# A graph layer on one core: turns of five short steps in place of four long ones

## The chip, the cores and the metric

The kernel runs on one core of a Trainium2 chip. Its time is the device time of one execution in microseconds (us), given as the median of several runs. The engines are PE (matrix multiply, with weight loads shown as PEld), DVE (vector), ACT (scalar), POOL (GpSimd) and SP, which here only issues DMAs. Each works through its own instructions in order and waits on semaphores for the others.

## What is computed

```python
h   = relu(layernorm(x))                          # x: 6250 x 128
m_x = edge_weight[:, None] * h[dst]               # 206250 edges, sorted by dst
m_e = edge_weight[:, None] * edge_attr_32         # 32 attributes an edge
agg = concat(segment_sum(m_x, src), segment_sum(m_e, src))
out = x + agg @ W + b                             # W: 160 x 128
```

The edges lie sorted by `dst`, so neighbours in the list gather from a narrow window of rows of `h`. Their targets `src` are spread over all nodes: 49 blocks (`NT`), an edge's block being `src` modulo 49, with up to 128 nodes in each.

## The kernel before

A head normalizes `x`, multiplies `h` by the first 128 rows of `W` into `g_rows` in HBM and finds the first `dst` of each part of the edge list. Then the edges are worked off in turns. There are two ways for an edge, and each turn does some of both.

*Scattered edges.* A group is `CH` = 8 chunks of 128 edges, one group a step. DVE makes one-hot rows `X_s` (`make_X`, 64 wide) and a matrix `S_s` of equal targets (`make_S`), ACT scales `X_s` by the edge weights (`scale`), PE sums edges of the same target (`sum_same`) and multiplies by the window of `g_rows` (`messages`), each in batches of up to three chunks (`BATCHES`), with ACT copying between (`copy_Ms`, `copy_rows`). DVE makes the indices (`make_index`: `later`, then `index`), and POOL adds the 128 rows of each chunk to one of three tables in HBM by an indirect DMA (L659), in turn over the tables. A scatter waits until the one before it into the same table has landed. `rows` has as many slots as a turn has steps, and `copy_rows` waits on `sent`, which is counted up with a group's last scatter.

*Routed edges.* `PE_CH` = 20 chunks a turn are ranked and put into places by matmuls. A turn ahead, `places`, `make_H`, the counting matmuls (`count_before`), `pick` and `make_pos` find an edge's block and its rank among the edges of that block in the same step. `make_OH` (L816) writes a one-hot row of `NT * CAP` + 1 columns for each edge of a chunk; `route` (L1048) multiplies the chunk's payload by it into `R_ps`, summed over the `RC` = 5 chunks of a step, so that 640 edges share `CAP` = 31 places a block. ACT copies the places to `SL` (`keep_slots`). A turn later `back` turns them around, a part of the blocks a step (`HIS`), `copy_T` brings them to SBUF, `make_D` makes masks of the source rows and `make_LW` of the target rows, `window_sum` (L1070) and `window_out` (L1080) multiply them, three or four blocks at a time (`HB`, 13 groups a turn), with `copy_Mr` between, and `add_O` (L838) adds the result to `xb_sb`.

A rank beyond the places, or a window too narrow, makes `all_passes` run everything again. In the profile it runs once.

The order on each engine is written out by hand in its `turn`, step by step; `one_pass` runs turns 0 and 1, a loop of 13 iterations with two turns each, turns 28 to 30, and `drain` for the last blocks. SP loads each scattered group one turn ahead, when `make_index` has freed its slot. After the turns the three tables are loaded, added to `xb_sb` and stored.

Of the kernel before, what the change touches and what calls it, by code (L numbers as in the profile page):

```python
# [5 lines left out]
ALU = mybir.AluOpType  # L6
ACT = mybir.ActivationFunctionType
AX = mybir.AxisListType
# [8 lines left out]
STEPS = 4  # L17
CH = 8
GROUP = CH * P
WIN_S = 64  # L20
BATCHES = [(0, 3), (3, 3), (6, 2)]
# [4 lines left out]
CAP = 31  # L26
# [3 lines left out]
EVEN = 112  # L30


def gnn_kernel(nc, x, src, dst, edge_attr, edge_weight, W, b, out):
# [6 lines left out]
    TURNS = 31  # L40
    S_EDGES = E - TURNS * PE_EDGES
    NG = TURNS * STEPS
    E0 = TURNS * PE_EDGES
    PAD = NG * GROUP - S_EDGES
# [18 lines left out]
    assert F == P and D == 32 and FULL_P == P - 1 and 0 <= PAD < GROUP and 4 * TURNS <= P and NG <= P  # L63
# [5 lines left out]
    ends_dram = nc.dram_tensor("ends_of_parts", (2, 2, NG), I32).ap()  # L69

    ctx = ExitStack()
    with ctx:
# [53 lines left out]

        dst_r = sb("dst_r", [NG, PE_EDGES // 4], I32)
        dst_s = sb("dst_s", [NG, GROUP], I32)
        ends = sb("ends", [NG, 2, 2], I32)
        ends_bc = sb("ends_bc", [P, 2, 2, NG], I32)  # L130
# [20 lines left out]
        src_g = ea_s[0:NG].rearrange("p s k d -> p (s k d)").bitcast(I32)  # L151
        src_by_chunk = src_bc[0:NG, 3, :].rearrange("p (k j) -> p k j", k=CH)
        wide_i = src_bc[:, 0:2, :].rearrange("p s c -> p (s c)").bitcast(I32)[:, 0:OHW]
# [3 lines left out]
        M_s = sb("M_s", [P, 2, 3, P], F32)  # L157
# [21 lines left out]
        OH = sb("OH", [P, OH_RING, OHW], BF16)  # L179
        SL = area_h[:].bitcast(BF16)[:, 0:2 * NT * SLOTS].rearrange("p (s h c) -> p s h c", s=2, h=NT)  # L180
# [103 lines left out]
        table_of = [c % TABLES for c in range(STEPS * CH)]  # L284

        def count(r, c=STEPS * CH):
            return table_of[:c].count(r)

        LAST = TURNS
        finals = [*((s, TURNS * 80) for s in edges_in), *((s, TURNS * 16) for s in window_in),  # L290
                  (redges_in[0], 64 * 16), (redges_in[1], 64 * 15), (rwindow_in[0], 16 * 16), (rwindow_in[1], 16 * 15),
                  (q_set, NG), (X_set, NG), (XW_set, NG), (S_set, NG), (Ms_ready, 3 * NG), (Ms_set, 3 * NG), (Y_ready, 3 * NG),
                  (rows_set, 3 * NG), (later_set, NG), (index_set, NG), (sent, NG), (slot_taken, NG + 2 * (TURNS - 2)),
                  *((s, TURNS) for s in (u_set, lo_set, block_set, H_set, second_set, pay_set, rank_set, rel_set, far_set, pos_set)),
                  (first_set, TURNS), (rest_set, TURNS), (cum_ready, 2 * TURNS), (picked_set, 2 * TURNS),
                  (OH_set, PE_CH * TURNS), (R_ready, PE_CH * TURNS), (SL_set, STEPS * TURNS),
                  (T_ready, STEPS * (TURNS + 1)), (T_set, STEPS * (TURNS + 1)),
                  *((s, NB * (TURNS + 1)) for s in (LW_set, Mr_ready, Mr_set, O_ready, O_added))]

# [29 lines left out]
        def routed(n, par):  # L329

            return 1 - par

# [14 lines left out]
        acc_in = [area_h, area_g, area_x]  # L347
# [5 lines left out]
        def _(sp):  # L353
# [43 lines left out]
            for a in range(2):  # L397
                for r in range(2):
                    sp.dma_start(ends_dram[a, r, :].unsqueeze(1), ends[:, a, r:r + 1]).then_inc(ends_out, 16)
# [4 lines left out]
            sp.dma_start(src_dram.rearrange("(g c) -> g c", c=GROUP), src_by_chunk.rearrange("g k j -> g (k j)")).then_inc(by_chunk_out, 16)  # L404
# [775 lines left out]
```

## Time and profile before

| | us |
|---|---|
| median of 3 runs | 2261.21 (2254.92 to 2268.23) |
| the profiled execution | 2252.51 |
| its span, first to last instruction | 2250.4 |

All durations below come from the profiled execution. An engine's busy share is its busy time over the span; a row of the timeline gives start, duration and what was done, with the idle time ahead of it and what ended it in brackets.

### The profile page before, as it was taken

The page shows a single profiled execution, that of the slowest core. Times are in us where ns is not written, and L with a number is a line of the kernel's source. Part 1 is how long each engine was busy: PE and PEld are TensorE (multiplying, and loading weights), DVE is VectorE, ACT ScalarE, POOL GpSimd, SP SyncE. Part 2 cuts the span into 40 slices and gives each one's busy share as a digit, 9 for nine tenths or more (in the row PEclk, how much of TensorE's full clock was granted, in tenths as well). Part 3 has the DMA queues.
Part 4 walks back from the last instruction along what each step waited for, and adds up shares of the span by engine and source line. Part 5 has one row for each costly group of instructions (what it writes and reads, how often), then busy time and mean ns, then how long its engine had stood idle before and what let it go on. Part 6 is the DMA issues. An engine that isn't in the chain of part 4 may idle for free.

```text
span 2250.4 us, 48081 instructions
## 1 busy us (share of the span) xinstructions
PE 1849.4 (82%) x14192; PEld 1615.8 (72%) x14192; DVE 1774.5 (79%) x4080; ACT 1054.9 (47%) x2545; POOL 1706.6 (76%) x1017
## 2 busy tenths in 40 slices
PE   2588889878899888989989898988989899888760
PEld 2477778767778777777777777777777787777650
DVE  5577788878798787878978787987879888887534
ACT  2454454545455454545545454544545455544310
POOL 3188888888788888878888887888887888878820
PEclk7799999989899999989999999998999999999765
DMA  8555555455545555554555555455555545554316
GB/s 230 186 96 82 77 76 84 75 78 89 78 72 89 79 89 82 79 87 72 91 79 81 88 78 90 70 89 81 78 88 80 92 71 88 77 85 57 33 11 230
DMA packets 274237, 199.02 MB, mean 88 GB/s; under 512 B 92635, under 2 KB 245922, under 8 KB 273424
## 3 DMA queue, kind: packets, MB, share of 16 engines
q0 software_dynamic: 142848, 64.45, 31.7%
q1 hardware_dynamic: 129342, 126.25, 19.4%
q10 hardware_dynamic: 1744, 4.60, 0.7%
q8 instruction: 150, 2.46, 0.5%
q14 instruction: 153, 1.25, 0.2%
HBM read 114.17 MB, written 81.64 MB: 87 GB/s over the span
## 4 chain that ended last, share of the span: by engine, by line
PE 42%; issue 15%; DVE 15%; DMA 11%; POOL 9%; ACT 2%; DVEq 1%; SPq 1%; POOLq 0%; ACTq 0%
PE Mr_ps L1070 12%; PE Or_ps L1080 11%; DMA table<-area_g,index 10%; POOL table L659 9%; PE R_ps L1048 7%; DVE area_x L830 6%; PE Ms_ps L1014 5%; PE Ys_ps L1024 5%; DVE area_x L821 4%; PE TC_ps L1061 3%; DVE OH L816 2%; DVE xb_sb L975 1%; DVE xb_sb L838 1%; ACT X_s L502 1%; ACT area_h L533 1%
## 5 line engine op out<-in xcount | busy, mean ns | idle before, releaser
L659 POOL DMA_INDIRECT table<-area_g,index x992 | 1685.4, 1699 | 438.6 <-issue 248.9
L1070 PE MATMUL Mr_ps<-area_x 124*128 124x128 f32 x3038 | 441.6, 288 | 125.3 <-DVE area_x L830 124.2
L838 DVE TENSOR_TENSOR xb_sb<-xb_sb,Or_ps 128x512 f32<-128x512 f32 (+1 forms) x403 | 262.4, 651 | 344.2 <-PE Or_ps L1080 343.1
L549 ACT COPY area_x<-Mr_ps 128x512 f32<-128x512 f32 (+1 forms) x403 | 226.3, 561 | 628.8 <-PE Mr_ps L1070 625.2
L1048 PE MATMUL R_ps<-OH,pay 128*101 128x512 bf16 x1860 | 517.6, 388 | 3.7 <-DVE OH L816 2.2
L1070 PEld LDWEIGHTS Mr_ps<-area_x 124*128 124x128 f32 x3038 | 382.8, 196 | 174.6 <-DVE area_x L830 170.3
L1080 PE MATMUL Or_ps<-G_r,area_x 128*128 128x128 f32 x3038 | 437.4, 288 | 46.5 <-ACT area_x L549 44.1
L1080 PEld LDWEIGHTS Or_ps<-G_r,area_x 128*128 128x128 f32 x3038 | 407.6, 202 | 93.4 <-issue 69.4
L816 DVE TENSOR_SCALAR OH<-wide,pos,valid 128x1520 bf16<-128x1520 f16 x620 | 452.9, 731 | 0.1
L830 DVE SCALAR_TENSOR_TENSOR area_x<-ramp,area_x 124x128 f32<-124x128 f32 x1519 | 431.2, 343 | 0.0
L1014 PE MATMUL Ms_ps<-area_g,X_s 128*97 128x128 f32 x1984 | 303.1, 286 | 63.7 <-issue 59.0
L1024 PE MATMUL Ys_ps<-G_s,M_s 97*128 97x129 f32 x1984 | 299.1, 285 | 31.0 <-ACT M_s L509 31.0
L1024 PEld LDWEIGHTS Ys_ps<-G_s,M_s 97*128 97x128 f32 x1984 | 275.0, 200 | 52.1 <-ACT M_s L509 36.2
L1014 PEld LDWEIGHTS Ms_ps<-area_g,X_s 128*97 128x97 f32 x1984 | 250.1, 172 | 78.1 <-issue 71.3
L516 ACT COPY area_g<-Ys_ps 128x387 f32<-128x387 f32 x372 | 166.2, 447 | 245.9 <-DMA table<-area_g,index 129.1
L1048 PEld LDWEIGHTS R_ps<-OH,pay 128*101 128x101 bf16 x1860 | 229.3, 130 | 70.8 <-issue 8.1
L502 ACT ACTIVATE X_s<-X_s,w_s 128x64 f32<-128x64 f32 x992 | 250.7, 342 | 0.0
L533 ACT CAST area_h<-R_ps 101x1519 bf16<-101x1519 f32 x124 | 181.4, 1463 | 31.2 <-issue 26.0
L509 ACT COPY M_s<-Ms_ps 97x384 f32<-97x384 f32 x372 | 165.4, 445 | 50.4 <-PE Ms_ps L1014 47.8
L821 DVE TENSOR_TENSOR area_x<-ramp,area_x 124x1152 f32<-124x1152 f32 x124 | 171.2, 1380 | 2.7 <-ACT area_x L543 2.7
L758 DVE TENSOR_TENSOR area_g<-src_bc,src_s 128x1024 f32<-128x1024 f32 x124 | 150.5, 1214 | 0.0
L1061 PEld LDWEIGHTS TC_ps<-sel,area_h 101*124 101x124 bf16 x1519 | 114.0, 148 | 33.6 <-ACT area_h L533 17.5
(114 smaller groups left out, 958.1 us busy)
## 6 DMA issues: line engine op xcount, KB each, us to landing
src_bc<-src_by_chunk_rows SPq DMA_DIRECT2D x124, 512.0 KB
ea_s<-in_edge_attr_dram SPq DMA_DIRECT2D x124, 128.0 KB
table<-area_g,index POOLq DMA_INDIRECT x992
ea_r<-in_edge_attr_dram SPq DMA_DIRECT2D x31, 320.0 KB
table<-zeros SPq DMA_DIRECT2D x3, 3136.0 KB, 17.8
G_s<-g_rows SPq DMA_DIRECT2D x124, 32.0 KB
area_h<-table SPq DMA_DIRECT2D x7, 448.0 KB, 7.2
area_g<-table SPq DMA_DIRECT2D x7, 448.0 KB, 10.3
```

The lines of the kernel that those rows point to most:

```text
L502: last = act.activation(X_s[:, es % 2, k, 0:WIN_S], X_s[:, es % 2, k, 0:WIN_S], ACT.Copy, scale=w_s[:, es, k:k + 1])
L549: act.copy(M_r[:, (par + 1 + j) % 2, 0:k, :], Mr_ps[:, 0:k * P].rearrange("p (k c) -> p k c", c=P)).then_inc(Mr_set, 1)
L659: pool.indirect_dma_start(tables[r], bass.IndirectOffsetOnAxis(index[:, s, k:k + 1], 0), rows[:, s, k, 0:F], None, bounds_check=bound, oob ...
L816: dve.tensor_scalar(OH[:, k % OH_RING, :], wide[:], pos[:, par, k:k + 1], valid[:, par, k:k + 1], ALU.is_equal, ALU.mult).then_inc(OH_set, 1)
L821: dve.tensor_tensor(XT[0:SLOTS, s % 2, 0:h, 0:WIN_R], ramp[0:SLOTS, 0:WIN_R].unsqueeze(1).to_broadcast([SLOTS, h, WIN_R]), XT[0:SLOTS, s % ...
L830: last = dve.scalar_tensor_tensor(LW[0:SLOTS, (par + 1 + j) % 2, i, :], ramp[0:SLOTS, :], XT[0:SLOTS, s % 2, h, XW - 1:XW], XT[0:SLOTS, s ...
L838: dve.tensor_tensor(xb_sb[:, h0:h0 + k, :], xb_sb[:, h0:h0 + k, :], Or_ps[:, 0:k * P].rearrange("p (k c) -> p k c", c=P), ALU.add).then_in ...
L1014: last = pe.matmul(Ms_ps[0:KS, c * P:(c + 1) * P], X_s[:, s % 2, k0 + c, :], S_s[:, s % 2, k0 + c, :], start=True, stop=True)
L1024: last = pe.matmul(Ys_ps[:, c * C1:(c + 1) * C1], M_s[0:KS, (3 * s + i) % 2, c, :], G_s[0:KS, s, :], start=True, stop=True)
L1048: last = pe.matmul(R_ps[0:PAY_N, c0:c1], pay[:, par, k, :], OH[:, k % OH_RING, c0:c1], start=k % RC == 0, stop=k % RC == RC - 1)
L1070: last = pe.matmul(Mr_ps[:, i * P:(i + 1) * P], XT[0:SLOTS, s % 2, h0 + i - HIS[s], 0:P], LW[0:SLOTS, (par + 1 + j) % 2, i, :], start=True ...
L1080: last = pe.matmul(Or_ps[:, i * P:(i + 1) * P], M_r[:, (par + 1 + j) % 2, i, :], G_r[:, 1 - par, :], start=True, stop=True)
```

## The change

Turns go from 31 with 4 steps to 32 with 5. The 20 routed chunks of a turn are ranked four at a time: 512 edges share 25 places a block. Blocks come back ten a step in three groups (15 groups a turn). A scattered group has 6 chunks in two batches, 162 groups with 972 scatters in place of 124 with 992; the last two groups and the last blocks fall into a turn 32 that routes nothing, in place of `drain`. `rows` and the loads of groups have five slots. The order on ACT, DVE and PE is new: DVE makes the index, an OH, the masks and the first LW ahead of `add_O` of the step before; PE issues `window_sum` of a group ahead of `window_out` of the group before it; ACT does `keep_slots` at the end of its own step. Head and tail follow the new sizes; the second and third tables change places at the end. In the turns below only added and kept lines stand; the removed ones are in the functions printed above.

```diff
-STEPS = 4
-CH = 8
+STEPS = 5
+CH = 6
...
-BATCHES = [(0, 3), (3, 3), (6, 2)]
+BATCHES = [(0, 3), (3, 3)]
...
-CAP = 31
+CAP = 25
...
+TURNS = 32
...
-    HIS = [0, 12, 24, 36, NT]
-    WIDE = HIS[4] - HIS[3]
-    HB = [(h, 4) for h in range(0, 40, 4)] + [(h, 3) for h in range(40, NT, 3)]
+    HIS = [0, 10, 20, 30, 40, NT]
+    WIDE = 10
+    HB = [(h + d, k) for h in range(0, 40, 10) for d, k in ((0, 4), (4, 3), (7, 3))] + [(h, 3) for h in range(40, NT, 3)]
     NB = len(HB)
-    BOFF = [0, 3, 6, 9, NB]
+    PER = 3
+    COUNTS = [(0, 2), (2, 2), (4, 1)]
...
+        def scatters(n, s):
+            return not isinstance(n, int) or n * STEPS + s < NG
...
-            with eng.Fori(1, 14) as half:
+            with eng.Fori(1, TURNS // 2 - 1) as half:
...
-            for n in range(28, TURNS):
+            for n in range(TURNS - 2, TURNS + 1):
...
             def copy_rows(n, s, i):
...
-                    after(act, sent, n * STEPS + s - 2)
+                    after(act, sent, n * STEPS + s - 3)
...
             def turn(n, half, par):
...
+                routes = not (fixed and n == TURNS)
                 for s in range(STEPS):
+                    j, t = PER * s, n * STEPS + s
+                    if s and two:
+                        copy_Mr(n, par, j - 1)
+                    elif before:
+                        copy_Mr(n - 1, 1 - par, NB - 1)
+                    if scatters(n, s):
+                        copy_Ms(n, s, 0)
                     if two:
+                        copy_T(n, par, s)
+                    if scatters(n, s):
+                        copy_rows(n, s, 0)
+                        copy_Ms(n, s, 1)
                     if prep and s == 0:
                         pieces_1(n + 1, 1 - par)
                     if prep and s == 2:
                         pieces_2(n + 1, 1 - par)
                     if two:
+                        copy_Mr(n, par, j)
+                    if scatters(n, s):
+                        copy_rows(n, s, 1)
                     if two:
+                        copy_Mr(n, par, j + 1)
+                    if scatters(n, s + 1):
+                        scale(t + 1, (s + 1) % STEPS, (par + s + 1) % 2)
+                    if routes:
+                        keep_slots(n, par, s)
             def drain():
+                copy_Mr(TURNS, TURNS % 2, NB - 1)
...
             def turn(n, half, par):
...
+                routes = not (fixed and n == TURNS)
                 for s in range(STEPS):
+                    j, t, k = PER * s, n * STEPS + s, RC * s
+                    if s and scatters(n, s - 1):
                         make_index(n, s - 1)
+                    elif s == 0 and two:
                         make_index(n - 1, STEPS - 1)
+                    if routes:
+                        make_OH(n, par, k + 1)
+                    if two:
+                        make_D(n, par, s)
+                        make_LW(n, par, j)
                     if s and two:
                         add_O(n, j - 1)
                     elif before:
+                        add_O(n - 1, NB - 1)
+                    if routes:
+                        make_OH(n, par, k + 2)
+                    if prep and s == 0:
+                        places(n + 1, 1 - par, half + par + 1)
+                        make_H(n + 1)
+                    if prep and s == 1:
+                        pieces_rest(n + 1, 1 - par)
+                    if prep and s == 3:
+                        pieces_3(n + 1, 1 - par)
                     if two:
                         make_LW(n, par, j + 1)
+                    if scatters(n, s + 1):
+                        make_X(t + 1, n + (s == STEPS - 1), (s + 1) % STEPS, (par + s + 1) % 2)
+                    if routes:
+                        make_OH(n, par, k + 3)
+                    if prep and s in (1, 2, 3):
                         pick(n + 1, s - 1)
                     if two:
                         add_O(n, j)
                         make_LW(n, par, j + 2)
+                    if scatters(n, s + 1):
+                        make_S(t + 1, (s + 1) % STEPS, (par + s + 1) % 2)
+                    if prep and s == STEPS - 1:
                         make_pos(n + 1, 1 - par)
                     if two:
                         add_O(n, j + 1)
+                    if routes and s < STEPS - 1:
+                        make_OH(n, par, k + RC)
                     elif prep:
                         make_OH(n + 1, 1 - par, 0)
             def drain():
+                add_O(TURNS, NB - 1)
...
             def turn(n, half, par):
...
+                routes = not (fixed and n == TURNS)
                 for s in range(STEPS):
+                    j, k = PER * s, RC * s
+                    if scatters(n, s):
+                        sum_same(n, par, s, 0)
+                    if two:
                         back(n, par, s)
                     if s and two:
                         window_out(n, half, par, j - 1)
                     elif before:
+                        window_out(n - 1, None, 1 - par, NB - 1)
+                    if routes:
+                        route(n, par, k)
+                    if scatters(n, s):
+                        messages(n, s, 0)
+                        sum_same(n, par, s, 1)
+                    if routes:
+                        route(n, par, k + 1)
+                    if prep and s in (1, 2, 3):
                         count_before(n + 1, s - 1, n, s)
                     if two:
                         window_sum(n, par, j)
+                    if scatters(n, s):
+                        messages(n, s, 1)
+                    if routes:
+                        route(n, par, k + 2)
                     if two:
+                        window_sum(n, par, j + 1)
                         window_out(n, half, par, j)
+                    if routes:
+                        route(n, par, k + 3)
                     if two:
+                        window_sum(n, par, j + 2)
                         window_out(n, half, par, j + 1)
             def drain():
+                window_out(TURNS, TURNS // 2, TURNS % 2, NB - 1)
```

## Rows read from the trace of the kernel before

**Rows 1.** The page, part 1: busy us, share of the span, instructions

```profile
PE 1849.4 (82%) x14192; PEld 1615.8 (72%) x14192; DVE 1774.5 (79%) x4080; ACT 1054.9 (47%) x2545; POOL 1706.6 (76%) x1017
```

**Rows 2.** The scatters' line: duration ns minimum/median/maximum, first and last start

```profile
L659 POOL DMA_INDIRECT table<-area_g,index x992: 1546/1552/3116, 102.1 to 2151.7; - x199
```

**Rows 3.** The waits: us in total, times, longest us

```profile
ACT area_g L516 <- DMA table<-area_g,index: 129.1, 30, 7.0
...
POOL table L659 <- DVE index L766: 76.6, 13, 72.9
```

**Rows 4.** The timeline, DVE, 30 turns and the drain: start us, us, what

```profile
129.87 0.22 DVE L764 SCALAR_TENSOR_TENSOR later<-area_g,limit,never 128x8 f32<-128x8 f32 x1
...
2115.20 0.23 DVE L764 SCALAR_TENSOR_TENSOR later<-area_g,limit,never 128x8 f32<-128x8 f32 x1
...
2196.02 0.55 DVE L838 TENSOR_TENSOR xb_sb<-xb_sb,Or_ps 128x384 f32<-128x384 f32 x1 [1.80 <-PE Or_ps L1080]
```

**Rows 5.** Stretches of one turn: us, busy (x) by engine, clock, DMA, GB/s

```profile
760.43:822.46 62.03, 56.16 (x457) 48.96 (x456) 55.77 (x128) 33.42 (x81) 51.42 (x32) 1.00 0.55 85
1218.80:1286.70 67.90, 58.71 (x457) 51.61 (x456) 55.51 (x128) 33.59 (x81) 54.43 (x33) 0.95 0.52 80
```

**Rows 6.** The timeline at the loop's jump, PE and DVE

```profile
1001.74 0.56 PE L1014 MATMUL Ms_ps<-area_g,X_s 128*97 128x128 f32 x3 [2.69 <-issue]
...
1003.61 0.23 DVE L764 SCALAR_TENSOR_TENSOR later<-area_g,limit,never 128x8 f32<-128x8 f32 x1 [2.04 <-issue]
```

**Rows 7.** The timeline, DVE, one step in the loop body

```profile
774.80 0.21 DVE L764 SCALAR_TENSOR_TENSOR later<-area_g,limit,never 128x8 f32<-128x8 f32 x1
...
776.11 0.69 DVE L838 TENSOR_TENSOR xb_sb<-xb_sb,Or_ps 128x512 f32<-128x512 f32 x1 [0.90 <-PE Or_ps L1080]
776.71 0.67 DVE L816 TENSOR_SCALAR OH<-wide,pos,valid 128x1520 bf16<-128x1520 f16 x1
777.30 1.35 DVE L821 TENSOR_TENSOR area_x<-ramp,area_x 124x1152 f32<-124x1152 f32 x1
778.57 1.14 DVE L830 SCALAR_TENSOR_TENSOR area_x<-ramp,area_x 124x128 f32<-124x128 f32 x4
779.62 0.91 DVE L816 TENSOR_SCALAR OH<-wide,pos,valid 128x1520 bf16<-128x1520 f16 x1
...
782.65 0.68 DVE L754 TENSOR_TENSOR X_s<-ramp,q_s 128x512 f32<-128x512 f32 x1
...
786.65 1.21 DVE L758 TENSOR_TENSOR area_g<-src_bc,src_s 128x1024 f32<-128x1024 f32 x1
```

**Rows 8.** The timeline, PE, around the head of that step

```profile
771.93 1.15 PE L1070 MATMUL Mr_ps<-area_x 124*128 124x128 f32 x8
772.91 0.81 PE L1048 MATMUL R_ps<-OH,pay 128*101 128x512 bf16 x3
773.56 0.81 PE L1061 MATMUL TC_ps<-sel,area_h 101*124 101x35 bf16 x12
774.21 0.88 PE L1014 MATMUL Ms_ps<-area_g,X_s 128*97 128x128 f32 x6
774.92 1.06 PE L1080 MATMUL Or_ps<-G_r,area_x 128*128 128x128 f32 x8
775.82 0.38 PE L1048 MATMUL R_ps<-OH,pay 128*101 128x512 bf16 x1
```

**Rows 9.** Groups by line and form: x count, busy us, mean ns, idle before

```profile
L782 DVE TENSOR_TENSOR H<-ramp,block_r 128x980 bf16<-128x980 f32 x31 | 36.6, 1180 | 3.2
L802 DVE TENSOR_REDUCE rank<-picked 128x20 f32<-128x980 f32 x31 | 36.1, 1164 | 0.0
```

**Rows 10.** The timeline, POOL, two scatters of that step

```profile
775.32 1.55 POOL L659 DMA_INDIRECT table<-area_g,index  x1 [0.31 <-issue]
...
787.12 2.17 POOL L659 DMA_INDIRECT table<-area_g,index  x1 [0.30 <-issue]
```

More of the change, by code:

```diff
@@ L419, in turn @@
                 fixed = isinstance(n, int)
+                if fixed and n == TURNS:
+                    return
                 for s in range(STEPS):
@@ L431, in turn @@
                     sp.sem_inc(slot_taken, 1)
-                    if not (fixed and n > TURNS - 2):
+                    if not fixed or scatters(n + 1, s):
                         load_group(s, n * STEPS + STEPS + s)
@@ L669, in between @@
                 for r in range(TABLES):
-                    pool.wait_ge(table_done[r], TURNS * count(r) * 16)
-                pool.inc_swdge_sem(table_done, [TURNS * count(r) * 16 for r in range(TABLES)], mode="sub")
+                    pool.wait_ge(table_done[r], NG * CH // TABLES * 16)
+                pool.inc_swdge_sem(table_done, [NG * CH // TABLES * 16] * TABLES, mode="sub")
                 pool.sem_inc(pass_over, 1)
@@ L925, in head @@
                     make_H(0)
-                    make_X(0, 0, 0)
-                    make_S(0, 0)
+                    make_X(0, 0, 0, 0)
+                    make_S(0, 0, 0)
                     pieces_rest(0, 0)
-                    pick(0, 0)
-                    pick(0, 1)
+                    for h in range(len(COUNTS)):
+                        pick(0, h)
                     pieces_3(0, 0)
@@ L1013, in sum_same @@
                 for c in range(k):
-                    last = pe.matmul(Ms_ps[0:KS, c * P:(c + 1) * P], X_s[:, s % 2, k0 + c, :], S_s[:, s % 2, k0 + c, :], start=True, stop=True)
+                    last = pe.matmul(Ms_ps[0:KS, c * P:(c + 1) * P], X_s[:, (par + s) % 2, k0 + c, :], S_s[:, (par + s) % 2, k0 + c, :], start=True, stop=True)
                 last.then_inc(Ms_ready, 1)
             def messages(n, s, i):
-                (k0, k), B = BATCHES[i], n * (3 * STEPS) + 3 * s + i
+                (k0, k), B = BATCHES[i], n * (2 * STEPS) + 2 * s + i
                 if i == 0:
@@ L1030, in count_before @@
                     pe.wait_ge(T_set, n * STEPS + s + 1)
-                after(pe, picked_set, m * 2 + h)
-                for g in range(2):
-                    k0 = (2 * h + g) * RC
+                after(pe, picked_set, m * 3 + h)
+                for g in range(groups):
+                    k0 = (g0 + g) * RC
                     to = TC_ps[:, g * RC * NT:(g + 1) * RC * NT]
@@ L1051, in back @@
             def back(n, par, s):
+                fixed = isinstance(n, int)
                 if s == 0:
@@ L1097, in turn @@
                     elif before:
-                        window_out(n - 1, None, 1 - par, 11)
-                    route(n, par, RC * s)
-                    messages(n, s, 0)
-                    sum_same(n, s, 1)
-                    if s == 0 and before:
-                        window_sum(n - 1, 1 - par, 12)
-                    route(n, par, RC * s + 1)
-                    if prep and s in (1, 2):
+                        window_out(n - 1, None, 1 - par, NB - 1)
[7 more added lines that the diff above has]
+                    if prep and s in (1, 2, 3):
                         count_before(n + 1, s - 1, n, s)
```

281 lines of the change are left out of this document (90 added, 191 removed).

## The prediction, made before the changed kernel had run

> **What bounds the kernel now.** I read the page first [rows 1]: PE is busy 82% of the span, DVE 79%, POOL 76%. None of the three is far from full, so the shares alone name no bound, and stages must be read. The scatters come next [rows 2]. A scatter takes 1.55 us at the median, and 0.30 us of issue stand ahead of it [rows 10], so 1.85 us is its floor, 32 x 1.85 = 59.2 us a turn. In the waits [rows 3] POOL has waited 76.6 us for `index` in 13 waits, nearly all of it the one wait before the first scatter (the longest is 72.9 us): in the loop POOL always has work. In the other direction ACT waited 129.1 us, 30 times, for a scatter to have freed a slot of `rows`. So POOL holds the others back at times, never the reverse.
>
> How often? A turn from `later` to `later` [rows 4]: 129.87 to 2115.20 us are 30 turns, 66.18 us each. But single turns differ: 62.0 us for one within the loop body, 67.9 us for one that holds the jump back to the loop's start, with POOL blocking neither [rows 5]. At the jump every engine stands still for what the profile calls issue, DVE 2.04 us, PE 2.69 us and more [rows 6]; the turn loses 67.9 - 62.0 = 5.9 us by it, once in two turns. The engines alone would therefore need 62.0 + 13 x 5.9 / 30 = 64.5 us, and the measured 66.18 us is 1.7 us more: that is POOL's part. Two limits stand within 3% of each other, and the reader should see that lowering one moves the kernel by 3% at most.
>
> In the 62.0 us turn DVE is busy 55.8 us and PE 56.2 us [rows 5]. DVE's idle time is that of `add_O` waiting for window_out: 0.90 us in the step shown [rows 7]. On PE [rows 8], window_sum, route, back, sum_same and window_out follow without a hole from 771.93 to 775.82: PE is the later one at that point, DVE in the rest of the step.
>
> **The change, part by part.** Prices are from start to start of neighbours in [rows 7, 8].
>
> *OH.* 20 a turn, 1226 columns in place of 1520. One is 0.59 us (776.71 to 777.30). Between nothing (all of it fixed) and in proportion (0.11 us); all 0.59 us over 1520 elements leave 0.39 ns each at most, while a plain f32 operation has 0.08 us beside 1.04 ns an element (`S_s` against `X_s`: 1024 in 1.21, 512 in 0.68), so most is elements. I take 0.09 us, 1.8 us a turn.
>
> *DVE's other operations.* The masks `D` are 960 elements (five) for 1152 (four): 1.27 becomes 1.07, +0.1 us a turn. `add_O` is 15 a turn for 13 with the same 49 blocks: +0.2. `make_S` and `make_X` shrink by a quarter and come five times: -0.2. `make_index`, about 0.4 us, comes once more: +0.4. Sum with OH: -1.3 us, so 54.5 us of DVE a turn.
>
> *PE.* route loses 294 of 1519 columns, 0.65 becomes 0.53, 2.4 us a turn; two scattered chunks a turn go (12 of 13.5 us of sum_same and messages together remain about 0.9 us lower), the counts 0.3. About -3.6 us, 52.5 us a turn.
>
> *The order.* This is what decides, so I walk a step. u is the moment at which PE has issued window_out(j), the four-block one. `add_O`(j) starts 0.29 us later (775.82 to 776.11) and takes 0.60; LW(j+2), three blocks, 3 x 0.26 = 0.79; window_sum(j+2) follows at once (0.06) with 0.72, then window_out(j+1) with 0.70, and 0.29 later `add_O`(j+1) can start, at u + 3.45. Before, PE had issued window_out(j+1) ahead of window_sum(j+2); now it is queued behind a matmul that waits for DVE, and so is DVE's OH for the next step behind `add_O`(j+1). DVE has meanwhile done only `make_S` (0.87) and waits 0.9 us. Then `add_O` 0.47, OH 0.55, index 0.44, OH 0.55, D 1.07, LW(j) 1.05: u + 7.6. Then PE: window_sum(j) 0.93, messages 0.69 (six matmuls, as sum_same's), route 0.53, window_sum(j+1) 0.72, window_out(j) 0.93, 0.06 of latency: the next u is at 11.45. DVE's own work in that half (add_O, OH, LW, X, OH) fits inside, with another 0.9 us of waiting. The wait of 0.90 us at `add_O`(j-1) that the old order had is gone, as LW(j) now stands ahead of it, but two such waits stand in its place. Steps 1 to 3 also hold a count on PE (0.4): 11.85 us. Step 4 has blocks of three only: 11.0. Step 0 has LW(1) behind `places` and `make_H` (0.8 and 1.1 us; H is 1180 ns by its row [rows 9]) and gets the end of `make_pos` (rank's reduction is 1164 ns by its row, with five small operations about 1.9 in all, half of it inside the 0.9 us wait): 13.8. Sum 3 x 11.85 + 11.0 + 13.8 = 60.4, and 0.1 us for the first matmul after each hole: about 60.8 us, against 62.0 before. ACT's `keep_slots`, moved to the step's end, is hidden: it starts when the step's last route is done and is over (1.2 us) before PE has issued window_sum, window_out and sum_same (2.1 us). If that cover were gone each step would gain up to 1.2 us.
>
> *The jump.* PE's hole still falls at sum_same, at the head of the turn; DVE reaches the point where it needs PE (D, through copy_T) later than before, so part is hidden: between 4.2 and 5.9 us, I take 5.0, 14 times. Engines alone: 60.8 + 14 x 5.0 / 31 = 63.1 us a turn.
>
> *POOL.* 30 scatters a turn, 55.5 us at the floor. Above the floor POOL lost 66.18 - 59.2 = 7.0 us a turn: long scatters, and waits for the table. These go with what DVE does in a turn, or with the number of scatters: 6.5 to 7.0 us, so 62.0 to 62.5 us. In the profile one scatter beside small operations took 1.55 us and one beside `make_S` 2.17 us [rows 10]. The Trainium skill (SBUF — State Buffer, Who interferes with whom) says that a DVE instruction with two inputs in SBUF holds up a GpSimd one that reads SBUF, and that a one-input operation in a two-port mode does so as well. By the first the stretch stays as it is, since the comparing operations change little; by the second the shorter OH would give back up to its 1.8 us a turn.
>
> *SP's queue* gets 162 x 6 DMAs for 124 x 6, each a quarter smaller, 5 groups ahead in place of 4; no wait of the loop in the trace is for them, so nothing. The head has two reductions over 1536 for 1024 elements (+1.1 us by 1.04 ns an element) and a smaller first group; nothing net. The first turn is its work without windows, unchanged: the second starts at 130.
>
> *The end.* Now 2115.20 to 2196.57 [rows 4], 81.4 us for the last blocks without scatters behind them; then 53.8 us of table loads, sums and output. Afterwards turn 32 holds 16 `add_O` for 15, of fewer blocks, and two scatter groups: 84 us. POOL's last scatter falls inside it as it does now.
>
> **Sum.** The engines' 63.1 us lie over POOL's 62.0 to 62.5 us, with 0.3 us for where they meet: 63.4 us. 130 + 31 x 63.4 + 84 + 53.8 = 2233 us of span, against 2250.4. The profiled execution had 2252.5 us beside its span, and the median of the runs is 2261.2, 8.7 us more. Forecast: 2233 + 2 + 9 = 2244 us, 0.8% faster. One us a turn is worth 31 us, so the 31st turn costs what the shorter turns give.
>
> **The rivals.**
> *POOL still sets the pace.* If DVE and PE lose less at the two new waits than I think (an end of the engines' turn is DVE's 54.5 us with the jump's 2.3), POOL's 62.0 us decide, or 60.2 if OH too is among what stretches the scatters, being 1.8 us a turn shorter: 130 + 31 x 60.2 to 62.3 + 138 gives 2145 to 2210 as measured. For: POOL never waited for `index` in the loop. Against: the walk.
>
> *Slower: window_out(j+1) behind window_sum(j+2).* The loop DVE to PE to ACT to DVE is closed twice a step now. If each step costs 0.18 us more than walked, the gain is gone (0.9 us a turn, 28 us); at 0.5 us it is 2.5 us a turn, 2320 us. For: both waits are on the path with nothing to cover them, and the walk of the old order in this manner misses about 2 us of its steps 3 and 0 together. Against: those two steps held the thirteenth group, which no longer exists.
>
> *Places run out.* With 25 places the fullest block of 512 edges must not exceed 25; counted in the inputs as drawn it holds exactly 25 (31 of 31 before). One more would start a second pass over everything, beyond 4000 us.
>
> **How the numbers follow.** Engines at 62.9 to 64.4 us a turn, 2228 to 2275 us: 45%. POOL or a better order, under 2228 us: 30%, 10 of it with OH's 1.8 us. Slower than 2275 us: 24%. A second pass: 1%. The range must reach POOL's pace (2190, 61.7 us a turn) and the dearer loop (2305, 65.4 us): 2190 to 2305 us; the likeliest case alone 2228 to 2275 us. Half a per cent, 11 us, is about what can be told from no change: under 2250 us 52%, within 22%, over 2272 us 26%.
>
> **What would show it.** OH at 0.50 us from start to start for 0.59; a turn within the loop body of 60 to 62 us, and one with the jump of 65 to 67 us; DVE waiting 0.9 us at the third `add_O` of a step; ACT's wait for POOL mostly gone, and waits of POOL for `index` in the loop. If ACT still waits over 100 us for slots, POOL sets the pace. If the body's turn is over 63 us, the dearer loop is it. A drop of PE's granted clock below 1.00 in the quick turns would make the walk wrong, as its PE prices are all from full clock.

## The result, and the profile after

The changed kernel takes **2181.15 us** (median of 4 runs, 2179.4 to 2181.95), against 2258.07 (4 runs, 2237.44 to 2268.23) before: a ratio of 0.967, 95% interval 0.960 to 0.974. The forecast was 2244 us with a range of 2190 to 2305, so the direction was right and the gain more than four times as large as forecast; the time lies 9 us below the range.

The page of the kernel after, part 1, answers to [rows 1], the scatters' line to [rows 2] (ns, minimum/median/maximum):

```profile
PE 1771.1 (81%) x14437; PEld 1578.5 (72%) x14437; DVE 1766.9 (81%) x4539; ACT 1102.8 (51%) x2581; POOL 1676.5 (77%) x997
...
L651 POOL DMA_INDIRECT table<-area_g,index x972: 1546/1593/2587, 98.2 to 2104.0; - x195
```

The busy shares look as before. The waits (us in total, times, longest) do not; they answer to [rows 3]:

```profile
DVE xb_sb L832 <- PE Or_ps L1062: 243.9, 289, 4.8
...
POOL table L651 <- DVE index L760: 136.4, 76, 67.9
```

Besides the one wait ahead of the first scatter, POOL now waits 68 us in 75 waits for `index`; before it waited next to nothing. ACT's wait for a slot of `rows`, 129.1 us in [rows 3], is 1.9 us in the trace after. POOL has become the one that follows.

DVE's timeline at the start of turn 1, at the start of turn 32 and at the last `add_O` answers to [rows 4]; the windows to [rows 5]: a turn without a jump, the two turns on either side of one, and two stretches of five steps from the middle of a turn, the second with the jump whole inside it:

```profile
124.04 0.23 DVE L758 SCALAR_TENSOR_TENSOR later<-area_g,limit,never 128x6 f32<-128x6 f32 x1
...
2061.06 0.22 DVE L758 SCALAR_TENSOR_TENSOR later<-area_g,limit,never 128x6 f32<-128x6 f32 x1
...
2124.47 0.55 DVE L832 TENSOR_TENSOR xb_sb<-xb_sb,Or_ps 128x384 f32<-128x384 f32 x1 [1.80 <-PE Or_ps L1062]
```

```profile
186.29:246.57 60.28, 52.65 (x446) 46.83 (x446) 53.23 (x138) 33.38 (x78) 50.80 (x31) 1.00 0.56 85
560.21:623.58 63.37, 56.23 (x461) 50.67 (x461) 53.12 (x136) 34.49 (x80) 53.62 (x33) 0.94 0.55 83
623.58:686.59 63.01, 52.02 (x431) 45.86 (x430) 53.47 (x137) 32.54 (x76) 52.62 (x31) 0.97 0.55 82
...
714.74:774.85 60.11, 52.63 (x448) 46.84 (x446) 53.05 (x137) 33.49 (x79) 50.97 (x31) 1.00 0.56 85
774.85:840.85 66.00, 55.60 (x448) 49.80 (x446) 53.22 (x138) 33.56 (x79) 51.20 (x31) 0.92 0.52 79
```

31 turns take 1937.0 us, 62.5 each. The 28 of the loop take 1760.0 (from 186.29 to 1946.33), 62.9 each; with 60.1 for a turn that touches no jump, its 13 jumps cost 5.9 us each, the difference of the two stretches of [rows 5] (over all such stretches the kernel before had 62.5 and 70.3 us, with POOL's limit in them). The signs that the prediction named, 60 to 62 us without a jump and 65 to 67 us with one, are met. The stretch from turn 32's start to the last addition is 64 us, where the drain before took 81.4.

One step of DVE, for [rows 7]:

```profile
211.52 0.60 DVE L810 TENSOR_SCALAR OH<-wide,pos,valid 128x1226 bf16<-128x1226 f16 x1
212.04 1.15 DVE L815 TENSOR_TENSOR area_x<-ramp,area_x 125x960 f32<-125x960 f32 x1
...
214.16 0.55 DVE L832 TENSOR_TENSOR xb_sb<-xb_sb,Or_ps 128x384 f32<-128x384 f32 x1
...
218.73 0.69 DVE L832 TENSOR_TENSOR xb_sb<-xb_sb,Or_ps 128x512 f32<-128x512 f32 x1 [0.93 <-PE Or_ps L1062]
...
220.12 0.95 DVE L752 TENSOR_TENSOR area_g<-src_bc,src_s 128x768 f32<-128x768 f32 x1
221.99 0.56 DVE L832 TENSOR_TENSOR xb_sb<-xb_sb,Or_ps 128x384 f32<-128x384 f32 x1 [0.92 <-PE Or_ps L1062]
```

The walk is seen here: OH to D takes 0.52 us, the step's first `add_O` waits for nothing, the other two wait 0.9 us each.

### The profile page after: what moved, and what is told of

It reads as the page before. It is cut to its first block, busy times and chain, and to the rows that moved or that the text cites. A ratio compares the mean times of both kernels' runs of the same rounds, so it can differ in the third digit from the quotient of the medians.

```text
span 2177.6 us, 50643 instructions
## 1 busy us (share of the span) xinstructions
PE 1771.1 (81%) x14437; PEld 1578.5 (72%) x14437; DVE 1766.9 (81%) x4539; ACT 1102.8 (51%) x2581; POOL 1676.5 (77%) x997
## 4 chain that ended last, share of the span: by engine, by line
PE 66%; DVE 18%; issue 9%; DMA 1%; ACT 1%; SPq 1%; DVEq 1%
PE Mr_ps L1052 18%; PE Or_ps L1062 16%; PE R_ps L1029 10%; DVE area_x L824 9%; PE Ms_ps L994 9%; PE Ys_ps L1004 9%; PE TC_ps L1043 4%; DVE xb_sb L832 3%; DVE OH L810 1%; DVE xb_sb L955 1%; DVE rank L796 1%; PE TC_ps L1018 1%; DVE area_g L752 1%; DMA area_g<-table 1%; PE TC_ps L1016 1%
## 5 line engine op out<-in xcount | busy, mean ns | idle before, releaser
L651 POOL DMA_INDIRECT table<-area_g,index x972 | 1655.5, 1703 | 419.7 <-issue 231.4
L1052 PE MATMUL Mr_ps<-area_x 125*128 125x128 f32 x3136 | 471.2, 289 | 212.0 <-DVE area_x L824 207.3
L1052 PEld LDWEIGHTS Mr_ps<-area_x 125*128 125x128 f32 x3136 | 391.7, 193 | 308.2 <-DVE area_x L824 294.1
L832 DVE TENSOR_TENSOR xb_sb<-xb_sb,Or_ps 128x384 f32<-128x384 f32 (+1 forms) x480 | 281.8, 587 | 244.2 <-PE Or_ps L1062 243.9
L824 DVE SCALAR_TENSOR_TENSOR area_x<-ramp,area_x 125x128 f32<-125x128 f32 x1568 | 451.5, 345 | 0.0
L1029 PE MATMUL R_ps<-OH,pay 128*101 128x512 bf16 (+1 forms) x1920 | 446.6, 342 | 3.2 <-DVE OH L810 2.4
L543 ACT COPY area_x<-Mr_ps 128x384 f32<-128x384 f32 (+1 forms) x480 | 243.4, 507 | 390.5 <-PE Mr_ps L1052 356.3
L810 DVE TENSOR_SCALAR OH<-wide,pos,valid 128x1226 bf16<-128x1226 f16 x640 | 386.5, 605 | 0.1
L815 DVE TENSOR_TENSOR area_x<-ramp,area_x 125x960 f32<-125x960 f32 (+1 forms) x160 | 180.8, 1130 | 42.5 <-ACT area_x L537 42.3
L529 ACT CAST area_h<-R_ps 101x1225 bf16<-101x1225 f32 x160 | 192.4, 1203 | 0.0
L752 DVE TENSOR_TENSOR area_g<-src_bc,src_s 128x768 f32<-128x768 f32 x162 | 154.2, 952 | 0.0
```

The lines of the kernel that those rows point to most:

```text
L543: act.copy(M_r[:, (par + 1 + j) % 2, 0:k, :], Mr_ps[:, 0:k * P].rearrange("p (k c) -> p k c", c=P)).then_inc(Mr_set, 1)
L651: pool.indirect_dma_start(tables[r], bass.IndirectOffsetOnAxis(index[:, s, k:k + 1], 0), rows[:, s, k, 0:F], None, bounds_check=bound, oob ...
L810: dve.tensor_scalar(OH[:, k % OH_RING, :], wide[:], pos[:, par, k:k + 1], valid[:, par, k:k + 1], ALU.is_equal, ALU.mult).then_inc(OH_set, 1)
L824: last = dve.scalar_tensor_tensor(LW[0:SLOTS, (par + 1 + j) % 2, i, :], ramp[0:SLOTS, :], at[:, XW - 1:XW], at[:, WIN_R + D:WIN_R + D + 1] ...
L832: dve.tensor_tensor(xb_sb[:, h0:h0 + k, :], xb_sb[:, h0:h0 + k, :], Or_ps[:, 0:k * P].rearrange("p (k c) -> p k c", c=P), ALU.add).then_in ...
L1029: last = pe.matmul(R_ps[0:PAY_N, c0:c1], pay[:, par, k, :], OH[:, k % OH_RING, c0:c1], start=k % RC == 0, stop=k % RC == RC - 1)
```

## The experiments

Times are medians of 4 runs where no other count is given. The kernel before, run beside each experiment, had medians of 2250 to 2268 us, and single runs spread over 2226 to 2293; kernels derived from the one after spread by 2 to 16 us and are compared with its 2181.15. The runs with scatters left out lack those messages in their output and serve for timing alone.

**Was POOL the bound, and is it now?** One chunk of every group fewer is scattered, in the kernel before and in the one after; the core of the edit:

```diff
-                    for k in range(CH):
-                        c = s * CH + k
+                    for k in range(CH - 1):
+                        c = s * (CH - 1) + k
```

Before, 28 scatters a turn. 

> The kernel before with one of the eight scattered chunks of every group not scattered: the eighth chunk's messages are missing from the output, everything else is done as before (28 instead of 32 scatters a turn). Theory: before the change POOL's queue of scatters set the pace, and PE, DVE and ACT without it need about 64.5 us a turn; its 66.2 us a turn then fall by 1.5 to 2 us, over 31 turns 45 to 60 us, the time to about 2200 to 2210. Rival: the engines themselves set the pace before, POOL only follows; the time stays within 8 us of 2258.

Measured: 2185.65 us, ratio 0.969 (0.961 to 0.977), below the expectation. In its trace a turn takes 63.9 us instead of 66.18, POOL waits for `index` as it does in the kernel after, and ACT's wait for POOL is gone:

```profile
ACT area_g L516 <- DMA table<-area_g,index: 2.7, 1, 2.7
...
POOL table L659 <- DVE index L766: 224.2, 66, 73.8
```

After, 25 scatters a turn. 

> The kernel after with one of the six scattered chunks of every group not scattered (25 instead of 30 scatters a turn): the sixth chunk's messages are missing from the output. Theory: after the change PE and DVE set the pace, at 63 us a turn, and POOL, at about 61, only follows; the time stays within 6 us of 2181. Rival: the 30 scatters still set the pace, as the 32 did; a sixth of them less lets a turn fall to the engines' own pace, by 1 us and more a turn, the time to 2150 or below.

Measured: 2179.24 us, no change. So POOL's 32 scatters held the kernel before back, by 2.25 us a turn on average in the traces, and 30 do not set the pace now. That fewer scatters merely leave DVE in peace is not the reason: DVE's busy time over the whole span falls by 9.5 us only (1774.5 to 1765.0). Four scatters a turn fewer, with nothing else changed, give 72 us, nearly all of the 77 us that the whole change gave.

**Is the order worth something by itself?** The kernel before with the new order of PE and DVE alone; the core of the edit:

```diff
-                        window_out(n, half, par, j)
                         window_sum(n, par, j + 1)
+                        window_out(n, half, par, j)
...
-                    if s and two:
-                        add_O(n, j - 1)
...
                     make_OH(n, par, RC * s + 1)
...
                     make_D(n, s)
                     make_LW(n, par, j)
+                    if s and two:
+                        add_O(n, j - 1)
```

> The kernel before with the new order of PE and DVE alone: the sum of window block j+1 issued ahead of the output of block j, the addition of the last block of a step moved behind the next window weights, the first sum of equal sources ahead of the transposes back. Nothing else is changed, 32 scatters a turn. Theory: POOL's queue sets the pace, so an order that shortens the engines' turn gains at most 10 us: 2245 to 2262. Rival: the order is where the gain is from; 2200 or below. A second rival: the new order is dearer for PE and DVE, the time rises by 10 us or more.

Measured: **2415.32 us**, ratio 1.070 (1.060 to 1.080): the second rival, far beyond its bound. The scatters' group (busy us, mean ns, idle time ahead), then two scatters on POOL and the masks D (L821) on DVE beside them, show the place:

```profile
L659 POOL DMA_INDIRECT table<-area_g,index x992 | 1858.3, 1873 | 426.0 <-issue 283.0 <-DVE index L766 76.5 <-DMA table<-area_g,index 66.6
```

```profile
471.85 2.74 POOL L659 DMA_INDIRECT table<-area_g,index  x1 [0.30 <-issue]
...
497.50 3.04 POOL L659 DMA_INDIRECT table<-area_g,index  x1 [0.30 <-issue]
```

```profile
471.71 1.46 DVE L821 TENSOR_TENSOR area_x<-ramp,area_x 124x1248 f32<-124x1248 f32 x1 [0.70 <-ACT area_x L543]
...
497.47 1.35 DVE L821 TENSOR_TENSOR area_x<-ramp,area_x 124x1152 f32<-124x1152 f32 x1
```

Both scatters start just after a D has started, and end 1.4 and 1.7 us after it has ended: a scatter that starts within a D does nearly all of its 1546 ns only behind it. Counted over the trace, 100 of the 124 Ds have a scatter start in their first 0.6 us here, 2.6 us long on average; in the kernel before 22 have. S does the same. A scatter is 1873 ns instead of 1699 on average, 2.228 us with its issue; times 32 that is 71.3 us, and a turn takes 71.5. ACT waits for it 224.8 us. POOL got no more work, it only met DVE at another moment.

That explains POOL. Whether the order also costs the engines, the same with 28 scatters tells (both edits as above). 

> The kernel before in the new order of PE and DVE (2415 us, where a scatter takes 1873 ns instead of 1699, 2.228 us with its issue, times 32 = 71.3 us a turn) with the eighth chunk of every group not scattered: its messages are missing from the output. Theory: that order cost time only through POOL, whose scatters it lengthened; 28 scatters at 2.23 are 62.4 us a turn and the engines need less than 65: the time falls to 2160 to 2220. Rival: the order is dearer for PE and DVE themselves, or for ACT behind them; the time stays above 2350.

Measured: 2258.56 us (10 runs), between the theory and the rival. Both have a share: without POOL's limit the order costs 73 us (against 2185.65), with it 153. The engines' own turn is 66.4 us in it, against 63.9 in the old order, which the theory had not expected. What costs these 2.4 us a turn was not tested in this kernel; in the one after, one pair of the same order costs 2.3 us, as shown below.

Then, with all 32 scatters, D and S cut into pieces, the arithmetic unchanged; D's part of the edit:

```diff
-                dve.tensor_tensor(XT[0:SLOTS, s % 2, 0:h, 0:WIN_R], ramp[0:SLOTS, 0:WIN_R].unsqueeze(1).to_broadcast([SLOTS, h, WIN_R]),
-                                  XT[0:SLOTS, s % 2, 0:h, WIN_R + V:WIN_R + V + 1].to_broadcast([SLOTS, h, WIN_R]), ALU.is_equal)
+                for a in range(0, h, 4):
+                    b = min(a + 4, h)
+                    dve.tensor_tensor(XT[0:SLOTS, s % 2, a:b, 0:WIN_R], ramp[0:SLOTS, 0:WIN_R].unsqueeze(1).to_broadcast([SLOTS, b - a, WIN_R]),
+                                      XT[0:SLOTS, s % 2, a:b, WIN_R + V:WIN_R + V + 1].to_broadcast([SLOTS, b - a, WIN_R]), ALU.is_equal)
```

> The kernel before in the new order of PE and DVE (2415 us), with two long f32 instructions of DVE cut into pieces that compute the same: the compare S of equal sources, 128x1024 in 1.22 us, into four, and the one-hots D, 1.38 us, into three. In that kernel's trace a scatter that starts inside S or D ends 1546 ns after S or D has ended; those two lengthen scatters by 197 of 325 us in all. Theory: POOL is held for as long as the one instruction of DVE lasts, so pieces of 0.3 to 0.5 us hold it a third as long; 130 us of scatters less, until the engines' 66.4 us a turn: 2265 to 2310. Rival: POOL does not get in between two pieces, the hold is as long as the pieces together, or the long scatters have another cause: 2400 or above.

Measured: 2308.45 us, 107 us less than uncut, though S takes 1.42 us in four pieces instead of 1.22 in one. A scatter's mean falls to 1771 ns, and what the scatters take beyond 1546 ns each from 325 to 223 us in all; the part of it that lies under D and S goes from 197 to 138 us. So the expectation holds in part. Uncut, none of 186 scatters held by D or S was held beyond that one instruction. Cut, 144 of the 218 that start within a piece end as if they waited for that piece at most, 1772 ns on average; the other 74 are held on into what stands behind it, 2564 ns. POOL gets in between two pieces in two cases of three; what decides it was not found.

**The prediction's slower rival: window_out(j+1) behind window_sum(j+2).** The second pair in the old order, in the kernel after:

```diff
-                        window_sum(n, par, j + 2)
                         window_out(n, half, par, j + 1)
+                        window_sum(n, par, j + 2)
```

> The kernel after with one pair of PE put back to the order of before: the output of block j+1 ahead of the sum of block j+2, in each of the five steps. In the trace after, the last addition of each step waits about 0.9 us for that output. Theory (the prediction's slower rival at work inside the new order): the wait lies on the chain of DVE and PE, five times a turn; without it a turn falls by up to 4.5 us, but POOL's pace of about 61 us a turn stops it there: 40 to 50 us less, 2130 to 2145. Rival: what DVE wins there PE loses again in waiting for the last sum's copy; within 8 us of 2181.

Measured: 2140.59 us, 41 us less. Here POOL's scatters (mean 1734 ns, 2.045 us with issue) make 61.3 us a turn, the turn takes 61.2, and POOL is 20 to 30 us behind its index: it is the bound again. The same with 25 scatters. 

> The kernel after with the second pair of PE in the old order (as in the run with that edit alone, 2140.6 us, where 30 scatters at 2.045 us make 61.3 us and a turn takes 61.2) and with the sixth chunk of every group not scattered: its messages are missing from the output. Theory: with that order POOL is the bound again, and the engines alone would need about 58 us a turn (62.5 less five waits of 0.9); with 25 scatters the time falls to 2040 to 2090. Rival: the engines' own pace in that order is 61 us, and POOL only stands close to it; within 10 us of 2140.

Measured: 2107.92 us, 60.2 us a turn, between the two expectations and 71 us below the same kernel in the new order (2179.24): the wait was worth 2.3 us of the engines' turn, not 4.5. With 30 scatters and D and the rest of the payload cut (two and four pieces), 

> The kernel after with the second pair of PE in the old order (2140.6 us, where POOL's 30 scatters set the pace at 61.3 us a turn), with D of DVE (1.13 us) and the rest of the payload (1.2 us) each cut into pieces that compute the same, D into two of five windows, the rest into four. Theory: as in the run before; those two hold scatters by some 70 us in that trace, and a half to two thirds of it goes, 1 to 1.5 us a turn, less what the pieces cost DVE: 2105 to 2130. Rival: no change or dearer by the pieces, 2137 or above.

Measured: **2118.38 us**, the lowest median of the kernels here that compute the whole output, ratio 0.944 to before (0.935 to 0.954) and 2.9% below the one after. A scatter takes 1697 ns, 2.015 us with issue: 60.5 us a turn, 60.6 measured. The engines' 60.2 us of the run with 25 scatters lie just under it, so both limits are now near.

**The jump.** Four turns in one round of the loop:

```diff
-            with eng.Fori(1, TURNS // 2 - 1) as half:
-                turn(half * 2, half, 0)
-                turn(half * 2 + 1, half, 1)
+            with eng.Fori(0, (TURNS - 4) // 4) as four:
+                for i in range(2):
+                    turn(four * 4 + (2 + 2 * i), four * 2 + (1 + i), 0)
+                    turn(four * 4 + (3 + 2 * i), four * 2 + (1 + i), 1)
```

> The kernel after with four turns in one round of the loop instead of two, 7 rounds instead of 14; every turn is the same. Theory: a turn that follows a jump or ends at one costs the pair 5.9 us, so 7 jumps less take off 41 us, less what POOL's 61 us a turn holds back: 2140 to 2155. Rival: what costs is that each turn's instructions come anew, jump or not, in a body twice as long: within 8 us of 2181.

Measured: 2139.72 us, 41 us less. Four turns in a row; the jump lies between the second and the third:

```profile
555.47:615.58 60.11, 52.64 (x447) 46.84 (x446) 53.06 (x138) 33.48 (x78) 50.90 (x31) 1.00 0.57 85
615.58:678.22 62.64, 51.61 (x431) 45.59 (x430) 53.17 (x138) 32.54 (x76) 52.73 (x32) 1.00 0.56 84
678.22:741.42 63.20, 55.76 (x461) 50.19 (x461) 53.15 (x136) 34.50 (x80) 53.45 (x33) 0.95 0.56 84
741.42:801.51 60.09, 52.63 (x447) 46.83 (x446) 53.05 (x137) 33.48 (x78) 50.95 (x31) 1.00 0.56 85
```

The cost belongs to the jump; the turns away from one are 60.1 us.

**The end.** Filler matmuls in the last turn alone, into a bank that nothing reads any more:

```diff
                     if routes:
                         route(n, par, k)
+                    else:
+                        warm(par, k)
```

> The kernel after with filler matmuls in the last turn alone, where it has no chunk to route: 4 times 3 matmuls a step into a bank that nothing reads any more, 1225 columns each time as a route has. Theory: in the last turn PE falls to the half clock after two steps, and its steps go from 10.9 to 14 us; with the fillers the clock stays, and the stretch from the last index to the last addition falls from 64 us to 52 to 58, the time by 6 to 12 us. Rival: the fillers only take PE's time (they need 0.5 to 1 us each and stand on its chain); 64 us or more, the time by up to 10 us longer.

Measured: 2171.16 us, 10 us less. Windows in the last turn (stretch, its length, busy of PE, PEld, DVE, ACT, POOL, granted clock, DMA, GB/s), in the kernel after and then with the fillers; a clock of 1.00 is the upper of the two levels, 2.4 GHz, and 0.62 a mix that lies mostly at the lower, 1.2 GHz:

```profile
2072.00:2086.00 14.00, 9.75 (x88) 8.93 (x87) 8.74 (x26) 4.38 (x9) 11.83 (x8) 1.00 0.37 35
2086.00:2100.00 14.00, 9.73 (x53) 8.96 (x52) 5.64 (x16) 2.00 (x4) 11.72 (x7) 0.63 0.36 33
2100.00:2114.00 14.00, 10.18 (x54) 9.20 (x53) 5.71 (x16) 1.97 (x4) 4.83 (x3) 0.62 0.21 18
```

```profile
2086.00:2100.00 14.00, 11.23 (x90) 9.04 (x88) 8.41 (x22) 2.94 (x6) 12.17 (x7) 1.00 0.38 34
2100.00:2114.00 14.00, 11.61 (x85) 9.27 (x85) 7.34 (x21) 2.93 (x6) 6.96 (x5) 1.00 0.27 23
```

The clock is 1.00 in the window with 88 matmuls and falls in those with 53 and 54; with the fillers there are 90 and 85 in these, PE keeps its full clock, and the stretch from turn 32's start to the last addition is 53.8 us for 64 (2064.62 to 2118.4). In the drain of the kernel before, three such matmuls for each of its 13 groups: 

> The kernel before with filler matmuls in the drain alone: for each of its 13 blocks three matmuls of 512, 512 and 495 columns into a bank that nothing reads any more. To be read from the stretch between the last index and the last addition, 81.4 us before. Theory: that stretch is long because PE runs at the half clock nearly throughout; with fillers the clock stays and it falls to 62 to 72. Rival: its order (one block after the other, each output ahead of the next sum's copy) makes it long; 78 or more.

Measured: 2263.21 us (one run), the stretch 89.5 us for 81.4. The granted clock stayed between 0.55 and 0.86, so the fillers cost and gave nothing back; what the full clock would be worth there was not shown.

**Two suspected sources.** OH as wide as before the change (`OHW = 1520`). 

> The kernel after with the one-hot rows OH written 1520 wide, as before the change, instead of 1226; the routes read the same 1225 columns. Theory: an OH takes 0.73 us again instead of 0.61; two of the four in a step stand on the chain of DVE and PE that sets the engines' pace, the other two behind other work; 10 times 0.12 a turn is 1.2 us, over 32 turns 30 to 40 us: 2210 to 2222. If all four stand on it: 2240 or above. Rival: DVE's OHs are hidden behind PE; within 8 us of 2181.

Measured: 2206.57 us, 25 us more and a little under the expectation. In its trace a mean OH is 698 ns for 605, and a turn of 63.45 us is about 1 us longer, ten times the 0.093 us. That fits two of the four OHs of a step on the path; which two was not shown.

The wait for slots one group tighter (`sent` up to `n * STEPS + s - 2` instead of `- 3`). 

> The kernel after with ACT's wait for POOL tightened by one group: before it writes the message rows of a group it waits for the scatters of three groups back instead of four, as if the rows had four places, as before the change, and not five. Theory: POOL stands only 1 to 5 us behind its index in most of the run after, so the place is long free; within 6 us of 2181. Rival: the fifth place is what took away ACT's 129 us of waiting; 2195 or above.

Measured: 2189.05 us, 8 us more, just outside the expectation. Turn 1 takes 67.0 us instead of 62.2, where POOL still works off the head; from the third turn on nothing differs. The fifth slot is worth those first turns and no more.

**Do the gains add up?** 

> The kernel after with three edits together: the second pair of PE in the old order (alone 2140.6 us), four turns in a round of the loop (alone 2139.7), filler matmuls in the last turn (alone 2171.2). Theory: the first edit already leaves POOL as the bound at 61.3 us a turn, so the second adds next to nothing to it, and the third its 7 to 10 us at the end: 2127 to 2138. Rival: POOL's scatters are as long as the work of DVE beside them makes them, and fewer pauses of DVE change that: the gains add up, 2100 or below, or they are lost, 2140 or above.

Measured: 2142.56 us, no better than the order alone. The scatters (2.055 us with issue) hold the turn at 61.5 us; the last additions are done by 2084 us, but POOL's last scatter ends at 2094, so the end's gain is lost too. Without the edit of the order: 

> The kernel after with four turns in a round of the loop (alone 2139.7 us) and filler matmuls in the last turn (alone 10 us less), the order of PE as it is after. Theory: at 61.2 us a turn engines and POOL are about level there, POOL finishes 8 us behind its index, so most of the fillers' 10 us stays: 2129 to 2136. Rival: the last scatters, not the last additions, then set the start of the final sums, as in the run with all three edits; within 5 us of 2140.

Measured: 2126.41 us, 3 us below the expectation; these two do add up. And the order, four turns a round and the cut instructions: 

> The kernel after with the second pair of PE in the old order, four turns in a round of the loop, and D and the rest of the payload cut in pieces. Theory: without its holds POOL needs about 60 us a turn, the engines, with half the jumps, 59; 2080 to 2115. Rival: POOL's scatters fall again into other instructions of DVE and stay at 61.3 us a turn; 2130 or above.

Measured: 2124.01 us, slower than the theory and no better than without the longer round (2118.38; the single runs overlap). A scatter takes 1707 ns, the turn of 60.8 us is again 30 times 2.030, and ACT waits 301 us for POOL.

## Why the forecast was wrong, step by step

What failed is the sum: its turns, 31 x 63.4 = 1965 us, measured 1937, and its end, 84 us, measured 64; the start and what was added for the runs beside the profile were also too high, so that nothing made up for the two. Which limit gives way to which was forecast rightly.

**POOL and the engines as two near limits: right, and mis-sized.** That POOL held the kernel before back is shown by 28 scatters, that it does not hold the one after by 25. In the 26 turns of the loop its part was 1.4 us a turn for the 1.7 forecast, and the engines alone need 64.6 us there for the 64.5. But of the 67 us that 28 scatters save between turn 1 and the drain, only 37 lie in the loop. Turn 1 gives 11 and the last three turns 19: there the engines alone take 59.2 and 59.4 us on average, where POOL kept the turns at 70.5 and 65.8. The prediction laid its 64.5 us over these turns too. After the change POOL's own pace was put at 62.0 to 62.5 us; 30 scatters at the 2.026 to 2.045 us of the two runs in which POOL kept level or set the pace (four turns a round, the second pair in the old order) are 60.8 to 61.3. The rival "POOL still sets the pace" gave 2145 to 2210 us and holds the time, but for a reason that the 25 scatters rule out.

**The engines' turn: the walk was nearly right.** A turn without a jump takes 60.1 us for 60.8, one of the loop with its jumps 62.9 for 63.1. The waits stand where the walk put them, and steps 1 to 3 (11.93, 11.80 and 11.87 us at the median) are within 0.15 us of it. Step 0 took 13.0 us and not 13.9, step 4 11.5 and not 11.1 (each with the 0.1 us for its first matmul); that these two partly cancel is luck.

**The sum's 31 x 63.4: failed.** Of its 28 us too many about 22 are the body's 0.7 us a turn, and 9 are the 0.3 us for where the limits meet, which with POOL at 61 us is nothing; the last turn prepares no other and takes 55.0 us, another 5. Against that the jump costs its full 5.9 us, not 5.0: a loop of 14 rounds jumps back 13 times, not 14, which makes 77 us for the 70 forecast, and turn 1 takes 2 us more than the others.

**The end: failed.** 84 us forecast, 64 measured, in proportion the largest miss of a term. It was scaled from a drain with 5.4 us an `add_O` at a clock of 0.61 to 0.68. Turn 32 has 4.0 us an `add_O`: its groups are of three blocks more often than of four, and two scatter groups are worked off in its first steps, in which the clock is 1.00. How much each of these gives was not taken apart. The fillers show what the later fall of the clock costs: 3.4 us an `add_O` where the clock stays.

**The rest.** The start was 124 us, not 130: 6 us. And 9 us were added because the median of the runs before lay above its profiled execution; the kernel after has 3.5 us between its span and its median, 7 us less than the 11 us forecast. Together 28 + 20 + 6 + 7 us and 1 us of the tail are the 63 us.

**The slower rival is real, but inside the walk.** Undoing the one pair of PE gives 41 us, 71 with POOL out of the way; the price of 2.3 us a turn had been paid in the 60.8 us. The rest of the new order was not undone in the kernel after, and the five short steps were not run without it, so what each of them is worth there stays open.

**OH as a stretcher of scatters.** The prediction left open whether DVE's one-input OH holds a scatter. In the trace after, 62 scatters that start in an OH with `pick` behind it take 1831 ns on average, 414 ns of OH being left, so they too are held to about 0.1 us before its end; and a scatter that starts under rank's reduction takes 1546 (30 of them). The Trainium skill (SBUF — State Buffer, Who interferes with whom) has both: it counts a one-input `tensor_scalar` in a two-port mode among the holders and a `tensor_reduce` not. The trace agrees with both. By the rule on `tensor_scalar` the prediction let the shorter OH give POOL up to 1.8 us a turn. POOL's pace did come out about 1 us below the forecast, but not by that: the part of the scatters beyond 1546 ns that lies under OH rose from 19 us in the kernel before to 57 us in the one after, as more scatters meet an OH, and a mean scatter is 1703 ns for 1699. What fell is POOL's idle time ahead of a scatter for the one before it into the same table, from 113.1 to 51.9 us.

## What to carry to other kernels

Where two engines stand within 3% of each other, test the nearer limit by leaving out some of one's work before reordering the other's: here four scatters a turn were nearly the whole gain, while the new order of PE and DVE made the kernel before slower with them (153 us) and without them (73 us). A change of order also moves the pace of the other engine, and that pace is not a constant: see what starts beside what. The stretch at the end of a kernel is to be costed at the clock that its own work will get, not at that of the stretch it replaces.

## What the runs showed of the hardware

A scatter that starts while DVE runs an instruction with two inputs in SBUF waits until about 0.1 us before the end of that one instruction: under S in the kernel before, 73 scatters took 2015 ns on average, with 588 ns of S left, where an unhindered one takes 1546. Under a plain addition with one input in PSUM, 60 scatters of the same trace took 1562 ns. One that starts first is scarcely lengthened: 26 scatters that started 0.4 to 0.6 us ahead of an S took 1546 ns in the trace after. So the order of DVE and PE alone moved the mean scatter from 1699 to 1873 ns, and with it a kernel bound by POOL by 153 us. The same cause fits the wide spread of the runs of the kernel before, 2226 to 2293 us; that was not tested.
